# Embedding bags: one 98-row counting pass per table, two gathered tables instead of five, long row loads

## The diff under test

Two tables are gathered instead of five, so 24 are counted instead of 21. A table is counted in one pass over all 98 low digits, in 16 chunks of 8 bag pairs (a round of one-hot work is two chunks). `counts` holds one table; the layout alternates between even and odd tables, so that a chunk goes where rows already summed stood. Gathers no longer add in the DMA: they land in a ring of 6 groups of 5 rows, and DVE adds the groups into one tile, which PE transposes in 5 matmuls. Table rows come in three transfers of 2, 2 and 3 blocks instead of seven of one. Several waits that other waits cover are gone.

```diff
-GATHERED = 5
+GATHERED = 2
-PARTS = 2
-PART_BLOCKS = (4, 3)
+ROW_BLOCK = 7
+ROW_BLOCKS = LOW // ROW_BLOCK
-CP = 16
-STRIDE = 64
+CP = 8
+CC = 2 * CP
+CHUNKS = PAIRS // CP
+IDX_TABLES = 2
+STRIDE = 128
-RAWS = 4
-RING = 4
+PIECES = ((0, 2), (2, 4), (4, 7))
+RING = 3
-ACT_LEAD = 6
-DVE_LEAD = 2
+ACT_LEAD = 4
+DVE_LEAD = 1
+GROUP = 5
+GROUPS = BAG // GROUP
+GROUP_RING = 6
+def unit_step(g):
+    return UNIT_STEPS * (2 * (NS - 1) * (g + 1) // GATHERS)
...
-        counts = [sb(f"counts{i}", [P, PART_ROWS[i], NB], F32) for i in range(PARTS)]
+        counts = sb("counts", [P, CHUNKS, ROW_BLOCK, CHUNKS, CC], F32)
...
+        def stored(t, k):
+            if t % 2 == 0:
+                return counts[:, 0:ROW_BLOCKS, :, place(k), :]
+            return counts[:, place(k), :, 0:ROW_BLOCKS, :].rearrange("p r a n -> p a r n")
...
+            def load_piece(t, j):
+                first, end = PIECES[j]
                 if t >= 1:
+                    sp.wait_ge(block_split, BLOCKS * (t - 1) + end)
...
-                        pool.indirect_dma_start(row_accs[:, g % 2, a * D:(a + 1) * D], None, all_rows,
-                                                **({"compute_op": ALU.add} if q >= FLIGHTS else {})) \
+            for m in range(GATHERS * GROUPS):
+                if m >= GROUP_RING:
+                    g, k = divmod(m - GROUP_RING, GROUPS)
+                    pool.wait_ge(group_added, ADDS * g + max(k, 1))
+                for n in range(m * GROUP, (m + 1) * GROUP):
+                    j = n % GROUP
+                    pool.indirect_dma_start(rows_in[:, m % GROUP_RING, j * D:(j + 1) * D], None, all_rows,
...
-            def sum_rows(g, lo, hi):
+            def sum_rows(t, a):
+                for r in range(ROW_BLOCK):
+                    row = a * ROW_BLOCK + r
+                    mm = pe.matmul(acc[:, 0:NB], planes[:, n % RING, row % BL, :, :].rearrange("p s d -> p (s d)").bitcast(F32R),
+                                   counted_row(t, a, r).bitcast(F32R), start=(row == 0), stop=(row == LOW - 1))
...
             def take_counts(step):
-                src = slots[:, step % SLOTS, :].bitcast(U8).rearrange("p (i l s) -> p l i s", i=CP, s=4)[:, 0:rows, :, 0:2]
-                act.activation(dst, src, ACT.Copy).then_inc(slot_emptied, 1)
+                src = slots[:, step % SLOTS, :].bitcast(U8).rearrange("p (i l s) -> p l i s", i=CP, s=4)[:, 0:LOW, :, 0:2] \
+                    .rearrange("p (a r) i s -> p a r i s", r=ROW_BLOCK)
+                act.activation(stored(t, k).bitcast(F32R).rearrange("p a r (i s) -> p a r i s", s=2), src, ACT.Copy) \
+                    .then_inc(slot_emptied, 1)
...
+            def add_group(g, k):
+                dve.tensor_tensor(bag_part[:, :], before, rows_in[:, m % GROUP_RING, :], ALU.add).then_inc(group_added, 1)
```

More of the change, by code:

```diff
@@ L54, with place @@
 SECOND = 256.0
-QUARTERS = 4
-QPAIRS = PAIRS // QUARTERS
-CP = 16
-STRIDE = 64
[L60 to L63, removed]
-SLOTS = 2
-HIGHS = 5
-LOWS = 2
-RAWS = 4
-RING = 4
-LATE = 1
-SPREAD = PCHUNKS - LATE
-ACT_LEAD = 6
-DVE_LEAD = 2
[L75 to L80, removed]
-GATHERS = GATHERED * UNITS
-GATHER_TABLES = 2
-GATHER_FIRST = 2
-GATHER_STEPS = 4
-W_RING = 2
[L86 to L95, removed]
+CP = 8
[3 more added lines that the diff above has]
+STRIDE = 128
+SLOTS = 2
+HALF_CHUNKS = 2
+HPAIRS = HALF_CHUNKS * CP
+ROUNDS = CHUNKS // HALF_CHUNKS
+HIGHS = 4
+LOWS = 3
+PIECES = ((0, 2), (2, 4), (4, 7))
+DENSE_PIECE = 2
+RING = 3
+LATE = 1
+ACT_LEAD = 4
+DVE_LEAD = 1
+HIGH_LEAD = 1
+DENSE_STEPS = (3, 4, 5, 6, 8)
+GATHERS = GATHERED * UNITS
+GROUP = 5
+GROUPS = BAG // GROUP
+GROUP_RING = 6
+ADDS = GROUPS - 1
+ADD_ROUNDS = 2
+UNIT_STEPS = CHUNKS // 2
+TURN_STEP = 2
+W_RING = 2
+assert LOW == BLOCKS * BL == ROW_BLOCKS * ROW_BLOCK and NB % P == 0 and 2 * D == P and BL == 2 * ROW_BLOCK \
+    and LOW <= STRIDE and ROW_BLOCKS == CHUNKS - 2 and BAG % GROUP == 0 \
+    and HIGHS == LOWS + HIGH_LEAD
+GATHERS = GATHERED * UNITS
+IDX_LOADS = -(-NS // IDX_TABLES)
+COUNTED_STEPS = NS * CHUNKS
+STEPS = COUNTED_STEPS + LATE + ROW_BLOCKS + 1
+def place(k):
+    return (k + ROW_BLOCKS) % CHUNKS
 def block_due(n):
     t, b = divmod(n, BLOCKS)
-    part = 1 if b >= PART_FIRST[1] else 0
-    return sums_start(PARTS * t + part) + SPREAD * (b - PART_FIRST[part]) // PART_BLOCKS[part]
+    return CHUNKS * (t + 1) + LATE + BL // ROW_BLOCK * b
+def unit_step(g):
+    return UNIT_STEPS * (2 * (NS - 1) * (g + 1) // GATHERS)
 def schedule():
@@ L171, in build @@
         hidden = [ctx.enter_context(nc.psum_tensor(f"hidden{k}", [P, 512], F32)) for k in range(UNITS)]
-        acc = [ctx.enter_context(nc.psum_tensor(f"acc{i}", [P, 512], F32)) for i in range(2)]
+        acc = ctx.enter_context(nc.psum_tensor("acc", [P, 512], F32))
+        turned = ctx.enter_context(nc.psum_tensor("turned", [P, 512], F32))
         consts_set = sem("consts_set")
@@ L177, in build @@
         tails_set = sem("tails_set")
-        last_tail_set = sem("last_tail_set")
         idx_loaded = sem("idx_loaded")
         digits_set = sem("digits_set")
-        block_loaded = [sem(f"block_loaded{i}") for i in range(RAWS)]
+        piece_loaded = [sem(f"piece_loaded{i}") for i in range(len(PIECES))]
         block_rounded = sem("block_rounded")
         block_split = sem("block_split")
-        low_hot = sem("low_hot")
-        high_hot = sem("high_hot")
+        hots_set = sem("hots_set")
         weighted_second = sem("weighted_second")
@@ L195, in build @@
         rows_ready = sem("rows_ready")
-        rows_added = [sem(f"rows_added{i}") for i in range(FLIGHTS)]
+        group_landed = [sem(f"group_landed{i}") for i in range(GROUP_RING)]
+        group_added = sem("group_added")
         dense_loaded = sem("dense_loaded")
@@ L224, in build, with counted_row @@
         place_of = {f: n for n, f in enumerate(order)}
[L226 to L232, removed]
+        def stored(t, k):
+            if t % 2 == 0:
+                return counts[:, 0:ROW_BLOCKS, :, place(k), :]
+            return counts[:, place(k), :, 0:ROW_BLOCKS, :].rearrange("p r a n -> p a r n")
+        def counted_row(t, a, r):
+            return counts[:, a, r, :, :] if t % 2 == 0 else counts[:, :, r, a, :]
         def feature_rows(f):
@@ L242, in hidden_step, with load_idx @@
             return min(features[f] + k, STEPS - 1)
-        gathered_bank = acc[0][0:D, NB:NB + P]
+        gathered_bank = turned[0:D, 0:P]
         @block.sync
         def _(sp):
-            def load_idx(t):
-                if t >= 1:
[L250 to L259, removed]
+            def load_idx(i):
+                if i >= 1:
+                    sp.wait_ge(digits_set, 2 * IDX_TABLES * i)
+                sp.dma_start(idx[0:IDX_ROWS, :, :], pair_idx[i]).then_inc(idx_loaded, 16)
+            def load_piece(t, j):
+                first, end = PIECES[j]
+                if t >= 1:
+                    sp.wait_ge(block_split, BLOCKS * (t - 1) + end)
+                elif j == DENSE_PIECE:
+                    sp.wait_ge(dense_product, 5)
+                sp.dma_start(raw[:, first:end, :, :],
+                             tables[t].rearrange("(p l) d -> p l d", l=LOW)[:, first * BL:end * BL, :]) \
+                  .then_inc(piece_loaded[j], 16)
             def load_weights(n):
-                if n < W_RING:
-                    sp.wait_ge(dense_product, 5)
-                else:
+                if n >= W_RING:
                     sp.wait_ge(hidden_added, n - W_RING + 1)
@@ L269, in load_weights, with freed @@
                 sp.dma_start(w1[0:rows, n % W_RING, :], src).then_inc(w_loaded[n % W_RING], 16)
+            def freed(t, j):
+                return block_due(BLOCKS * (t - 1) + PIECES[j][1] - 1) - DVE_LEAD
             load_idx(0)
+            sp.wait_ge(dense_loaded, 16 * 5)
             weights = 0
[L273 to L286, removed]
+            for t in range(NS):
+                for j in range(len(PIECES)):
+                    while weights < len(order) and t >= 1 and \
+                            (weights < W_RING or features[order[weights - W_RING]] + 2 < freed(t, j)):
+                        load_weights(weights)
+                        weights += 1
+                    load_piece(t, j)
+                    if (t, j) == (0, DENSE_PIECE):
+                        sp.dma_start(w_ends[0:D + 1, :], ow1_first).then_inc(first_w_loaded, 16)
+                        sp.dma_start(ob2[:, :], ob2_in).then_inc(last_w_loaded, 16)
+                if t % IDX_TABLES == 0 and t // IDX_TABLES + 1 < IDX_LOADS:
+                    load_idx(t // IDX_TABLES + 1)
+                if t == 1:
                     sp.wait_ge(first_hidden_added, 1)
@@ L297, in _ @@
         def _(pool):
+            pool.iota(iota[:, :, :], pattern=[[1, P], [0, 2]], base=0, channel_multiplier=0).then_inc(iota_ready, 1)
             pool.dma_start(bag_idx[:, :], bag_idx_in).then_inc(bag_idx_loaded, 16)
```

(145 more changed lines are left out.)

101 lines of the change are left out of this document (39 added, 62 removed).

## The program it belongs to

```python
# 26 tables of 12500 x 64, bags of 50 indices, batch 2048
dense_x = mlp(dense_features, d_w1, d_b1, d_w2, d_b2)              # 512 -> 512 -> 64
pooled = vmap(lambda tbl, idx: take(tbl, idx, axis=0).sum(axis=1))(tables, sparse)
features = concatenate([dense_x, transpose(pooled, (1, 0, 2)).reshape(B, -1)], axis=1)
return mlp(features, o_w1, o_b1, o_w2, o_b2)                       # 1728 -> 512 -> 1
```

## The kernel as it stood

| | before |
|---|---|
| time, median of 3 runs | 1103.69 us (1103.6 to 1103.7) |
| profiled execution: span of its slowest core (core 0), the only time it has | 1101.3 us |
| spans of the 8 cores in it | 1080.8 to 1101.3 us |
| busy: POOL, DVE, ACT, PE | 878.5, 608.6, 599.3, 563.1 us |
| chain that ended last, by engine | POOL 68%, issue 22%, DMA 6%, PE 2% |
| table loads, gathers | 147 of 448 KB, 500 |

### One profiled run, no edit

One profiled execution on the slowest core, in us unless ns is written; L12 is line 12 of the kernel. 1 busy time (PEld: TensorE's weight loads), 2 busy tenths in 40 slices (PEclk: granted clock), 3 DMA queues, 4 the chain that ended last, 5 costly groups with the idle time before them and its releaser, 6 DMA issues.

```text
span 1101.3 us, 20283 instructions; the slowest of 8 cores (1080.8 to 1101.3 us)
## 1 busy us (share of the span) xinstructions
PE 563.1 (51%) x7822; PEld 483.9 (44%) x7822; DVE 608.6 (55%) x616; ACT 599.3 (54%) x520; POOL 878.5 (80%) x515
## 2 busy tenths in 40 slices
PE   4860585078309712970586068309712980486065
PEld 3760474067208612760475056307612770375054
DVE  8990397059507930990297049607930990298032
ACT  5990396069308921990396059408921990297053
POOL 8888788878878887888788878887887888788820
PEclk9995698588758965995698579758965985699578
DMA  5552255235324531552255235424531552156220
GB/s 162 141 139 32 50 139 123 18 95 138 78 18 111 125 76 17 145 135 33 52 133 125 18 82 136 94 18 105 130 77 17 142 137 33 24 143 142 17 66 1
DMA packets 88675, 95.56 MB, mean 87 GB/s; under 512 B 60859, under 2 KB 63765, under 8 KB 88582
## 3 DMA queue, kind: packets, MB, share of 16 engines
q1 hardware_dynamic: 28150, 75.89, 23.0%
q0 software_dynamic: 58624, 16.67, 15.1%
q10 hardware_dynamic: 1808, 1.71, 0.5%
HBM read 94.22 MB, written 0.00 MB: 86 GB/s over the span
## 4 chain that ended last, share of the span: by engine, by line
POOL 68%; issue 22%; DMA 6%; PE 2%; ACT 0%; DVE 0%; POOLq 0%; ACTq 0%; DVEq 0%
POOL row_accs L334 67%; DMA row_accs<-tables,bag_idx_sb 6%; PE acc L373 1%; POOL hot_high L305 1%; PE slots L356 1%; PE acc L408 0%; POOL bag_idx_sb L320 0%; ACT counts L512 0%; PE hidden L424 0%; ACT planes L480 0%; DVE hot_high L624 0%; DVE planes L585 0%; POOL row_accs L316 0%; POOL iota L301 0%; POOL ident L311 0%
## 5 line engine op out<-in xcount | busy, mean ns | idle before, releaser
L334 POOL DMA_INDIRECT row_accs<-tables,bag_idx_sb x500 | 864.2, 1728 | 171.5 <-issue 146.6
L512 ACT ACTIVATE counts<-slots 128x1792 fp32r<-128x1792 uint8 (+1 forms) x336 | 486.6, 1493 | 470.1 <-PE slots L356 468.9
L553 DVE TENSOR_TENSOR hot_low<-iota,low 114x1792 bf16<-114x1792 uint16 (+1 forms) x168 | 164.3, 978 | 457.5 <-PE slots L356 451.7
L373 PE MATMUL acc<-counts,planes 128*128 128x256 f32 x2058 | 329.6, 302 | 0.8 <-DVE planes L585 0.8
L373 PEld LDWEIGHTS acc<-counts,planes 128*128 128x128 f32 x2058 | 275.2, 198 | 3.1 <-issue 3.0
L408 PE MATMUL acc<-ident,row_accs 128*64 128x128 f32 x240 | 46.2, 345 | 443.9 <-DMA row_accs<-tables,bag_idx_sb 443.9
L356 PE MATMUL slots<-hot_low,hot_high 115*128 115x42 bf16 (+1 forms) x5376 | 202.4, 188 | 79.4 <-DVE hot_low L580 55.6
L356 PEld LDWEIGHTS slots<-hot_low,hot_high 115*128 115x128 bf16 x5376 | 172.5, 99 | 145.6 <-issue 138.6
L408 PEld LDWEIGHTS acc<-ident,row_accs 128*64 128x64 f32 x240 | 34.7, 176 | 450.6 <-issue 447.9
L553 DVE TENSOR_TENSOR hot_high<-iota,high 114x4096 bf16<-114x4096 uint16 x84 | 192.4, 2290 | 2.5 <-DVE hot_high L604 0.6
L585 DVE TENSOR_TENSOR planes<-raw,planes 128x896 fp32r<-128x896 f32 x147 | 158.4, 1089 | 4.0 <-ACT planes L480 4.0
(11 more groups left out here) (26 smaller groups left out, 24.0 us busy)
## 6 DMA issues: line engine op xcount, KB each, us to landing
raw<-tables SPq DMA_DIRECT2D x147, 448.0 KB
row_accs<-tables,bag_idx_sb POOLq DMA_INDIRECT x500
w<-ow_counted SPq DMA_DIRECT2D x21, 256.0 KB, 4.0
w<-ow_gathered SPq DMA_DIRECT2D x10, 128.0 KB, 2.6
idx<-pair_idx SPq DMA_DIRECT2D x21, 57.0 KB
hot_high<-dw_t ACTq DMA_DIRECT2D x1, 1024.0 KB, 13.6
w<-dense_t ACTq DMA_DIRECT2D x1, 512.0 KB, 4.9
w_ends<-ow SPq DMA_DIRECT2D x1, 256.0 KB, 4.0
```

The source lines that it names most:

```text
L334: pool.indirect_dma_start(row_accs[:, g % 2, a * D:(a + 1) * D], None, all_rows, bass.IndirectOffsetOnAxis(ap=bag_idx[:, g * BAG + j:g * B ...
L373: mm = pe.matmul(acc[t % 2][:, 0:NB], planes[:, b % RING, row % BL, :, :].rearrange("p s d -> p (s d)").bitcast(F32R), counts[part][:, n, ...
L512: act.activation(dst, src, ACT.Copy).then_inc(slot_emptied, 1)
L553: return dve.tensor_tensor(dst, a, b, ALU.is_equal)
```

## Measured

New time over old: 0.7296, so faster.

The changed kernel took 803.6 us (median of 4 runs, 800.55 to 810.8) against 1103.64 us, a ratio of 0.7296 with a 95% interval of 0.7248 to 0.7345; the ratio and its interval are of the two runs that count as fast, 800.55 and 810.8 us. The forecast was 777 us, 748 to 815.

The account below looks back on a forecast made before the run. Gathers on POOL set the pace before; with 200 off the path, DVE's work bounds a table at about 30.9 us. 24 x 30.9 = 742 us, plus 8 before, about 25 behind and 2 between span and time: 777 us, range 748 to 815.

Parts of the forecast that it names:

- The price of a counted table: Counting, per table: DVE's 29.0 us now, +0.7 us compares, +0.6 us group adds, 30.3 us; at 98% about 30.9 us.
- The ends: Outside the 24 tables: some 8 us before the first chunk, about 25 us behind the last, with 98 rows summed there.
- The sum: Whole kernel: 24 x 30.9 = 742 us, plus 8, about 25, and 2 us between span and time: 777 us.
- The other side: ACT's count copies, in runs of 16 numbers, might double from 1493 ns: some 53 us a table, kernel 1307 us; slower 0.03.
- The feared doubling of ACT's copy: ACT's 16 copies a table: doubling the 1493 ns copy would add 24 us to ACT's 28.5 us a table.

## Review

### Why the prediction was right, and where it was 27 us short

**The cause of the result.** The forecast said that 500 gathers on POOL set the pace and that taking 300 away puts the rest off the path. That was right, and it is shown: with two gathered tables instead of five, each unit of 50 gathers summed after every fourth table instead of every second, and nothing else changed, the kernel before fell from 1103.6 to 761.5 us, and PE's wait for gathers, 443.9 us, was gone. The rest of the change brought nothing on top; the changed kernel took 813.3 us on the same chip, and on the four cores that had no delayed signals (the failed step, below) 772 to 776 against 733 to 739 us. It gains only where gathers still set the pace: with five gathered tables, everything else as changed, the kernel took 1030.4 us and those four cores 880 to 888, since POOL needed 1.62 us for a gather there and 2.07 us before.

**The price of a counted table.** The forecast said 30.9 us a table, from DVE's work of 30.3 us at 98%. Measured on core 0: 30.5 us, with 29.2 us of DVE work at 96%. The size was right, in part by luck: DVE's work was put too high, and waiting that is not DVE's was left out. The kernel before with two gathered tables alone takes 29.1 us a table; over the counting this makes 33 us, in which ACT has no more work (649 us against 652) but stands idle 50.9 us instead of 14.6, most of it waiting for PE's chunks. With the gathers and the 18 us of DVE's group adds taken out, cores 0 to 3 stayed at 775 to 777 us, so DVE's work alone is not what a table waits for. Part of it is the order of PE's program: PE stood 36.6 us in all before the last layer's matmuls, for ACT's copy of the sums that had only just been finished; with these matmuls three steps later a table took 30.0 us, and the cores without delayed signals 761 to 764 us. The remaining 0.9 us a table over the kernel that counts in two parts was not separated. Candidates are halved compares (192 of 1224 ns against 96 of 2291, 15 us), group adds (18 us), tighter buffers, and PE's clock, for which the forecast had no term: core 0 spent 142 us at its lower level (0.50, 1.2 GHz), in most tables from that wait on, against 65 us in the kernel with two gathered tables alone.

**The ends.** The forecast allowed 8 us ahead of the first chunk and 25 us behind the last count. Measured on core 0: 8.0 us, and 31.4 us from the start of the last copy: the 98 rows summed there take 14.9 us of PE, and PE waits twice for copies (4.0 us). The 6 us too few here and the 9 us too many in the 24 tables nearly cancel.

**The failed step.** The sum held for six of the eight cores (773 to 782 us against 777) but the metric is the slowest core, at 799. The forecast had no term for a loss on single cores. While gathers run beside the counting, PE's signal that a chunk is done came up to 12.2 us late on two cores, and ACT, DVE and then PE stood still: these two began the second table 21 to 25 us behind the others. Started a table later, the gathers took the delays along; without gathers there was not one late signal, and all cores lay within 775 to 785 us. The same late signals are in the trace of the kernel before, on cores 4 to 7, 154 to 323 us in all; there PE had to wait for the gathers anyway, and these cores were no slower than the others (1081 to 1097 us against 1088 to 1101). They could have been found before the forecast.

**The other side.** The feared doubling of ACT's copy did not come: 1514 ns against 1493, with runs of 16 numbers and one dimension more.

**What stays open.** Why the signals are late, and why on one die of the chip only, no run here shows.

### What to carry to other kernels

Where one engine's queue sets the time, split a large change by that queue first: here two constants, how many tables are gathered and how often a unit is summed, gave more than the whole change. The rest helped only while gathers set the pace; without that it gave some 40 us back, 33 in the counting, where ACT waited longer for PE, and 11 behind the last count. A wait that costs nothing under the old bound comes to light under the new one, so look for it on every core and not only on the slowest. When a consumer is placed in the program right behind its producer's last step, move it some steps later before anything is made faster.

### What the runs showed of the hardware

A gather that adds in the DMA costs POOL more than one that only writes. On core 0 of the kernel before, beside an idle DVE, an adding gather kept POOL busy for 1.55 us (193 of them) and a writing one for 0.96 us (30); beside a DVE that was busy for over 80% of the gather, it was 2.15 us (177) and 1.54 us (72). To each comes 0.27 to 0.31 us of issue. In the changed kernel a writing gather took 1.77 us on average (1.47 and 0.30); where DVE stood still they went out every 1.21 us (0.94 and 0.27). The Trainium skill's page "SBUF — State Buffer" (Who interferes with whom) says that DVE and GpSimd share one pair of ports by an exclusive lock; the shorter gathers beside an idle DVE agree with that.

PE's chunk signals were late only while gathers ran or within 10 us after one, in every trace here, by up to 53.7 us in the kernel with five gathered tables, and on the cores of one die in each trace (cores 0 to 3 in the changed kernel's first profile, 4 to 7 in the others that have gathers). On core 3 of that first profile the delay grew from 0.4 to 12.1 us over eight chunks, and the last of these signals came 3.2 us after the last gather of the stretch. Gathers come faster beside a DVE that stands still, so a delay may feed itself until the ring of gathered rows is full; no run tested that. The same page of the Trainium skill says that only that shared pair makes engines wait and that PE waits for nobody; it says so of the ports of SBUF, and the late signals show that a chunk of PE can still be seen late, though not where it is held up. The Trainium skill's page "Perfetto Trace Analysis" (Summary: the profiler window per engine type) says that a matmul's recorded end is an estimate; so the trace cannot tell a late signal from a late last matmul.
